# GpSimd's gathers written out without a loop, with their indices read from the whole index tile

## The chip, the cores and the metric

The kernel runs on one core of one Trainium2 chip. The metric is the device time of one execution in microseconds (us), and where several executions were timed the median of them is given. The profile is one more execution, taken by the hardware profiler; its times count from the first instruction of the core. The engines in it are PE (TensorE matmuls), PEld (TensorE weight loads), DVE (VectorE), ACT (ScalarE), POOL (GpSimd) and SP (SyncE, which only issues transfers here).

## The reference

A recommendation model's tower over 2048 rows. Each row has 26 indices, one for each of 26 tables of 64 floats a line; what follows works on the gathered lines.

```python
e = jnp.stack([tbl_0[ids[:, 0]], ..., tbl_25[ids[:, 25]]], axis=1)   # 2048 x 26 x 64
x = layer_norm(dense_t @ Wd.T, gd, bd)
y = layer_norm(jnp.einsum('bnd,ed->bne', e, Ws), gs, bs)
y = layer_norm(jnp.einsum('bne,pn->bep', y, Wsi), gsi, bsi)
T = jnp.concatenate([x[:, None, :], jnp.swapaxes(y, 1, 2)], axis=1)  # 33 features a row
Z = jnp.einsum('bnd,bmd->bnm', T, T)
z = layer_norm(Z[:, TRIL_I, TRIL_J] @ Wl.T, gl, bl) * mask
h = jnp.concatenate([z, dense_t], axis=1)
h = jnp.maximum(h @ W_top1 + b_top1, 0.0)
h = jnp.maximum(h @ W_top2 + b_top2, 0.0)
return h @ W_top3
```

## The kernel before

The 2048 rows are cut into 16 tiles of 128 rows, one row to a partition. A tile is cut into four units of 32 rows for the work after the gather, and four tiles make a supertile, for which the last layers are computed at once. Each engine has a program of its own, and semaphores tie the programs together; the order on each engine is written by hand.

**The gathers** are GpSimd's whole work after some constants. `ids` holds all indices, 128 x 16 x 26. For each tile GpSimd waits until the tile two before it has been written out of the same buffer (`s_sw`, two buffers `emb`), copies the tile's 26 columns of indices from `ids` into a small tile `idx` (L435), waits for that copy, and issues 26 indirect transfers (L441), one a table, each of which fetches 128 lines of 64 floats into `emb`. The first two tiles are written out, the other fourteen stand in a loop of seven passes with two tiles each. The gathers of a tile count in four groups of 8, 6, 6 and 6 tables (`TAB0`, `s_gat`).

**What follows on each tile:** for each of the four groups TensorE waits for the group, transposes it (L547) and multiplies it (L556), VectorE gets from that the variance of each line, and after the fourth group VectorE scales the whole tile (L1154). SyncE writes the scaled tile to memory and reads it back by units. For each unit then TensorE, ScalarE and VectorE form the 33 features and their products (L1169 is VectorE's scaling of the features). TensorE runs the transposes six units (`LEAD`) ahead of the features, and its steps for a unit stand in one fixed order, so a wait for a group of gathers holds up whatever stands behind it. The last layers of a supertile are spread over TensorE's steps for the units of the next one; those of the last supertile come alone at the end. TensorE, ScalarE, VectorE and SyncE have loops of their own, of which nothing is changed.

Of the kernel before, what the change touches and what calls it, by code (L numbers as in the profile page):

```python
# [8 lines left out]
I32 = mybir.dt.int32  # L9
# [6 lines left out]
NTAB, D = 26, 64  # L16
# [6 lines left out]
P = 128  # L23

TILE = 128
NTILE = ROWS // TILE
# [51 lines left out]
def interaction_tower(nc, a, out):  # L78
# [5 lines left out]
    with ExitStack() as ctx:  # L84
        ctx.enter_context(nc.allow_non_contiguous_dma(reason="bias vectors, once"))

        def sb(name, shape, dt=F32):
            return ctx.enter_context(nc.sbuf_tensor(name, shape, dt))
# [4 lines left out]
        def sem(name):  # L93
            return ctx.enter_context(nc.semaphore(name))
# [52 lines left out]


        ids = sb("ids", [P, NTILE, NTAB], I32)
        idx = [sb(f"idx{i}", [P, NTAB], I32) for i in range(2)]  # L150
        emb = [sb(f"emb{i}", [P, NTAB * D]) for i in range(2)]
        emb_t = [sb(f"emb_t{i}", [P, 512]) for i in range(2)]
        prod = [sb(f"prod{i}", [P, 512]) for i in range(2)]
# [51 lines left out]
        s_ld = {n: sem(f"ld_{n}") for n in ("ws", "wd", "wsi", "vec", "gsi", "w1", "w2", "w3", "b1", "b2",  # L205
                                            "gl", "bl", "wl", "dense")}
        s_ids = sem("ids_loaded")
        s_idx = sem("tile_ids_ready")
        s_begun = sem("gather_tiles_begun")
        s_gat = [[sem(f"gathered{i}_{u}") for u in range(4)] for i in range(2)]  # L210
        s_sw = [[sem(f"scaled_written{i}_{h}") for h in range(2)] for i in range(2)]
        s_xl = [sem(f"unit_loaded{u}") for u in range(UPT)]
# [196 lines left out]
        @block.gpsimd  # L409
        def _(pool):  # L410
            nc.gpsimd.memset(ident[:], 0.0).then_inc(s_const, 1)
            nc.gpsimd.memset(group_mask[:], 1.0).then_inc(s_const, 1)
            nc.gpsimd.memset(ones[:], 1.0).then_inc(s_const, 1)
            nc.gpsimd.memset(mean_e[:], 1.0 / E_DIM).then_inc(s_const, 1)
            nc.gpsimd.memset(mean_o[:], 1.0 / MAXD).then_inc(s_const, 1)
            nc.gpsimd.memset(mean_p[:], 1.0 / PROJ).then_inc(s_const, 1)
            nc.gpsimd.memset(gbd[:], 0.0).then_inc(s_const, 1)
            nc.gpsimd.memset(wp[0][:], 0.0).then_inc(s_const, 1)
            nc.gpsimd.memset(wp[1][:], 0.0).then_inc(s_const, 1)
            pool.wait_ge(s_const, 9)  # L420
            nc.gpsimd.affine_select(out=ident[:], in_=ident[:], compare_op=ALU.not_equal, fill=1.0, base=0,
                                    pattern=[[-1, P]], channel_multiplier=1).then_inc(s_const, 1)

            nc.gpsimd.affine_select(out=group_mask[:], in_=group_mask[:], compare_op=ALU.is_ge, fill=0.0, base=0,
                                    pattern=[[-NTAB, BPG]], channel_multiplier=1).then_inc(s_const, 1)
            pool.wait_ge(s_const, 11)
            nc.gpsimd.affine_select(out=group_mask[:], in_=group_mask[:], compare_op=ALU.is_ge, fill=0.0,
                                    base=NTAB - 1, pattern=[[NTAB, BPG]], channel_multiplier=-1
                                    ).then_inc(s_const, 1)

            def gather(tile, parity, earlier):
                if not isinstance(earlier, int) or earlier > 0:
                    for h in range(2):
                        pool.wait_ge(s_sw[parity][h], 16 * earlier)
                nc.gpsimd.tensor_copy(idx[parity][:], ids[:, tile, :]).then_inc(s_idx, 1)  # L435
                pool.wait_ge(s_idx, tile + 1)

                pool.sem_inc(s_begun, 1)
                for u in range(4):
                    for n in range(TAB0[u], TAB0[u + 1]):  # L440
                        nc.gpsimd.indirect_dma_start(  # L441
                            emb[parity][:, n * D:(n + 1) * D], None, tables[n],
                            bass.IndirectOffsetOnAxis(ap=idx[parity][:, n:n + 1], axis=0),
                        ).then_inc(s_gat[parity][u], 16)

            pool.wait_ge(s_ids, 16)
            gather(0, 0, 0)
            gather(1, 1, 0)
            with pool.Fori(1, NTILE // 2) as h:
                gather(2 * h, 0, h)  # L450
                gather(2 * h + 1, 1, h)

# [833 lines left out]
```

## Time and profile before

| | us |
|---|---|
| median of 3 runs | 718.17 |
| the 3 runs | 716.62, 718.17, 721.18 |
| span of the profiled execution, first to last instruction | 713.3 |
| GpSimd busy in the span | 444.8 |
| TensorE's matmuls busy in the span | 575.0 |
| VectorE busy in the span | 441.4 |

The profiled execution is known by its span; the median of the runs is 4.9 us above that, which is the time that a run has around its span. Busy shares are means over the whole span. GpSimd's gathers end at 582 us, and for the rest of the span it has nothing to do.

### The profile page before, as it was taken

What the parts mean: (1) busy time and instruction counts of PE and PEld (TensorE: products, weight loads), DVE (VectorE), ACT (ScalarE), POOL (GpSimd) and SP (SyncE); (2) the same over time, 40 slices, a digit from 0 to 9 for tenths busy, and PEclk for the clock granted to TensorE, in tenths of its full rate; (3) what the DMA queues carried; (4) which work ended last, traced back from release to release, by engine and by line L of the source; (5) the groups of instructions that cost most, each with busy time, mean ns of one, the idle gap of its engine ahead of it and who ended that gap; (6) DMA issues with size and microseconds to landing.
All of it is one profiled execution on the core that took longest, in us unless ns stands there. A gap on an engine that the chain in (4) does not pass through costs nothing.

```text
span 713.3 us, 15910 instructions
## 1 busy us (share of the span) xinstructions
PE 575.0 (81%) x6229; PEld 372.8 (52%) x6229; DVE 441.4 (62%) x831; ACT 298.7 (42%) x519; POOL 444.8 (62%) x448
## 2 busy tenths in 40 slices
PE   2784889675758586978696997995859999979988
PEld 1562556454545455655554665673636665544343
DVE  4247787864848465868485774885857858760020
ACT  0421254443425344546343555563435556631212
POOL 6778777777777777777777777777777740000000
PEclk9996699797979898999797998998989999989999
DMA  7335142515151765151517651425166514025000
GB/s 172 114 87 115 24 100 47 118 26 120 24 118 25 162 150 125 26 121 24 121 26 158 153 123 29 97 48 119 26 145 156 120 33 97 2 43 127 1 0 0
DMA packets 95575, 59.19 MB, mean 83 GB/s; under 512 B 67132, under 2 KB 83132, under 8 KB 95516
## 3 DMA queue, kind: packets, MB, share of 16 engines
q1 hardware_dynamic: 78404, 39.65, 25.9%
q0 software_dynamic: 13312, 13.66, 9.9%
q10 hardware_dynamic: 3800, 5.02, 2.2%
q8 instruction: 46, 0.75, 0.4%
q14 instruction: 13, 0.11, 0.0%
HBM read 37.83 MB, written 20.46 MB: 82 GB/s over the span
## 4 chain that ended last, share of the span: by engine, by line
POOL 44%; PE 22%; issue 16%; DVE 9%; DMA 4%; ACT 4%; SPq 1%; POOLq 0%; DVEq 0%; ACTq 0%
POOL emb L441 44%; PE ps_gm L556 2%; DMA scaled_d<-emb 1%; PE ps_a L678 1%; PE ps_a L668 1%; PE ps_b L678 1%; DVE v L1160 1%; PE ps_b L668 1%; PE ps_q L569 1%; DVE mov L1169 1%; DMA gram<-in_L_rec_Wd 1%; PE ps_a L661 1%; ACT sq L850 1%; PE ps_b L686 1%; PE ps_y L668 1%
## 5 line engine op out<-in xcount | busy, mean ns | idle before, releaser
L441 POOL DMA_INDIRECT emb<-in_tbl,idx x416 | 437.8, 1052 | 135.0 <-issue 121.6
L1160 DVE TENSOR_REDUCE v<-sq 128x32 f32<-128x1024 f32 x64 | 78.0, 1219 | 53.3 <-ACT sq L850 47.0
L547 PE MATMUL ps_tr<-ident,emb 128*128 128x128 f32 x208 | 40.1, 313 | 77.8 <-DMA emb<-in_tbl,idx 73.5
L547 PEld LDWEIGHTS ps_tr<-ident,emb 128*128 128x128 f32 x208 | 27.9, 159 | 114.4 <-DMA emb<-in_tbl,idx 89.3
L556 PE MATMUL ps_gm<-gbd,emb_t 128*128 128x128 f32 x416 | 70.1, 314 | 19.1 <-ACT emb_t L824 18.6
L569 PE MATMUL ps_q<-wbd,xe 104*128 104x128 f32 x512 | 83.6, 315 | 2.3 <-DMA xe<-scaled_d 2.0
L847 ACT COPY cen<-ps_y 128x1024 f32<-128x1024 f32 x64 | 64.7, 1011 | 43.9 <-PE ps_y L588 38.2
L1169 DVE TENSOR_TENSOR mov<-cen,r 128x1024 f32<-128x1024 f32 x64 | 78.5, 1226 | 2.2
L569 PEld LDWEIGHTS ps_q<-wbd,xe 104*128 104x128 f32 x512 | 73.6, 222 | 5.5 <-issue 3.0
L824 ACT COPY emb_t<-ps_tr 128x512 f32<-128x512 f32 (+1 forms) x64 | 32.3, 505 | 97.3 <-PE ps_tr L547 96.8
L556 PEld LDWEIGHTS ps_gm<-gbd,emb_t 128*128 128x128 f32 x416 | 60.2, 219 | 23.6 <-ACT emb_t L824 22.0
L1137 DVE TENSOR_TENSOR prod<-ps_gm,emb 128x512 f32<-128x512 f32 (+1 forms) x64 | 37.6, 588 | 52.8 <-PE ps_gm L556 52.2
L850 ACT ACTIVATE sq<-ps_y 128x1024 f32<-128x1024 f32 x64 | 66.1, 1033 | 0.0
L598 PE MATMUL ps_r<-mov,cen 128*32 128x34 f32 x4096 | 59.8, 211 | 2.9 <-DVE mov L1174 1.4
L588 PE MATMUL ps_y<-qt,wp 128*128 128x512 f32 x124 | 62.0, 624 | 0.0
L598 PEld LDWEIGHTS ps_r<-mov,cen 128*32 128x32 f32 x4096 | 50.3, 120 | 20.0 <-issue 13.6
L1174 DVE TENSOR_TENSOR mov<-mov,xt 128x16 f32<-128x16 f32 x128 | 18.7, 186 | 56.9 <-ACT mov L854 51.8
L578 PE MATMUL ps_y<-select,bias_t 96*128 96x512 bf16 x128 | 40.9, 402 | 0.0
L1140 DVE TENSOR_REDUCE var_b<-prod 128x8 f32<-128x512 f32 (+1 forms) x64 | 37.5, 586 | 2.2
L854 ACT ACTIVATE mov<-r 128x32 f32<-128x32 f32 x64 | 17.0, 266 | 50.2 <-DVE r L1165 50.2
L588 PEld LDWEIGHTS ps_y<-qt,wp 128*128 128x128 f32 x124 | 25.6, 206 | 22.1 <-issue 17.8
L1205 DVE TENSOR_TENSOR wl_low<-wl_low 128x512 f32<-128x512 f32 x12 | 8.3, 692 | 43.9 <-ACT wl_low L888 43.6
(201 smaller groups left out, 791.5 us busy)
## 6 DMA issues: line engine op xcount, KB each, us to landing
scaled_d<-emb SPq DMA_DIRECT2D x32, 416.0 KB, 4.9
xe<-scaled_d SPq DMA_DIRECT2D x64, 208.0 KB
emb<-in_tbl,idx POOLq DMA_INDIRECT x416
gram_d<-gram SPq DMA_DIRECT2D x16, 256.0 KB
gram<-in_r_dense_t ACTq DMA_DIRECT2D x1, 2048.0 KB, 10.7
gram_d<-gram SPq DMA_DIRECT2D x16, 128.0 KB
f_sb<-gram_d SPq DMA_DIRECT2D x8, 256.0 KB
f_sb<-gram_d SPq DMA_DIRECT2D x12, 98.0 KB
```

The lines of the kernel that those rows point to most:

```text
L441: nc.gpsimd.indirect_dma_start(emb[parity][:, n * D:(n + 1) * D], None, tables[n], bass.IndirectOffsetOnAxis(ap=idx[parity][:, n:n + 1], a ...
L547: last = tr(ps_tr[:, m * P:(m + 1) * P], emb[par][:, c0:c0 + P], ident[:])
L556: last = mm(ps_gm[:, m * P:(m + 1) * P], emb_t[f % 2][:, m * P:(m + 1) * P], gbd[:], start=True, stop=True)
L569: last = mm(ps_q[:, g * P:(g + 1) * P], xe[u][:, g * P:(g + 1) * P], wbd[:].rearrange("r j p -> r (j p)"), start=True, stop=True)
L578: mm(ps_y[:, a_, :], bias_t[:], select[:].rearrange("k b p -> k (b p)"), start=True, stop=False)
L588: last = mm(ps_y[:, a_, :], wp[a_][:], qt[k % 2][:], start=False, stop=True)
L598: last = mm(ps_r[PROJ * j:PROJ * (j + 1), 2 * g + a_, :], cen[k % 2][:, a_, g, j, :], mov[k % 2][:, a_, g, j, :], start=True, stop=True, t ...
L847: cp(cen[k % 2][:], both).then_inc(s_c, 1)
L850: nc.scalar.activation(sq[:], both, ACT.Square).then_inc(s_sq, 1)
L1137: tt(prod[f % 2][:, 0:w], ps_gm[:, 0:w], emb[par][:, TAB0[u] * D:TAB0[u] * D + w], ALU.mult).then_inc(s_gmr, 1)
L1160: nc.vector.tensor_reduce(v2[:], sq[:].rearrange("e a g j p -> e (a g j) p"), AX.X, ALU.add).then_inc(s_v2, 1)
L1169: tt(m[:, :, 0:PROJ], cen[p][:].rearrange("e a g j p -> e (a g j) p"), r2[:].rearrange("e a g j -> e (a g j)").unsqueeze(2).to_broadcast([ ...
```

## The change

GpSimd's loop over the tiles becomes a Python loop, so that all 416 gathers are written out. The copy of the tile's indices into `idx`, the semaphore that tells of it, and the wait for that semaphore are gone, and so is `s_begun`, for which nobody waits. Each gather takes its indices from the column of `ids`. The wait for the buffer (`s_sw`) stays, now ahead of the first gather of a tile instead of ahead of the copy. The other engines' programs are as before.

```diff
-        idx = [sb(f"idx{i}", [P, NTAB], I32) for i in range(2)]
...
-        s_idx = sem("tile_ids_ready")
-        s_begun = sem("gather_tiles_begun")
...
                 if not isinstance(earlier, int) or earlier > 0:
                     for h in range(2):
                         pool.wait_ge(s_sw[parity][h], 16 * earlier)
-                nc.gpsimd.tensor_copy(idx[parity][:], ids[:, tile, :]).then_inc(s_idx, 1)
-                pool.wait_ge(s_idx, tile + 1)
-
-                pool.sem_inc(s_begun, 1)
                 for u in range(4):
                     for n in range(TAB0[u], TAB0[u + 1]):
                         nc.gpsimd.indirect_dma_start(
                             emb[parity][:, n * D:(n + 1) * D], None, tables[n],
-                            bass.IndirectOffsetOnAxis(ap=idx[parity][:, n:n + 1], axis=0),
+                            bass.IndirectOffsetOnAxis(ap=ids[:, tile, n:n + 1], axis=0),
                         ).then_inc(s_gat[parity][u], 16)

             pool.wait_ge(s_ids, 16)
             gather(0, 0, 0)
             gather(1, 1, 0)
-            with pool.Fori(1, NTILE // 2) as h:
+            for h in range(1, NTILE // 2):
                 gather(2 * h, 0, h)
                 gather(2 * h + 1, 1, h)
```

On GpSimd, before, the loop's body stands for two tiles, and after the loop's return comes the end of the program (`scaled_written0_1` and its like are `s_sw`, `tile_ids_ready` is `s_idx`):

```order
L435 ISA [waits scaled_written0_1,scaled_written0_0]
L435 COPY idx<-ids 128x26
L436 REGISTER_ALU
L441 DMA emb<-in_tbl,idx 128x64 [waits tile_ids_ready]
L441 DMA emb<-in_tbl,idx 128x64 x25
L435 ISA [waits scaled_written1_1,scaled_written1_0]
L435 COPY idx<-ids 128x26
L436 REGISTER_ALU
L441 DMA emb<-in_tbl,idx 128x64 [waits tile_ids_ready]
L441 DMA emb<-in_tbl,idx 128x64 x25
L449 REGISTER_ALU
L449 COMPARE_AND_BRANCH
```

On GpSimd now, from the first gather of all (which waits for `ids`) to tile 3, after which the same pair of rows repeats for each tile:

```order
L434 DMA emb<-in_tbl,ids 128x64 [waits ids_loaded]
L434 DMA emb<-in_tbl,ids 128x64 x51
L434 DMA emb<-in_tbl,ids 128x64 [waits scaled_written0_1,scaled_written0_0]
L434 DMA emb<-in_tbl,ids 128x64 x25
L434 DMA emb<-in_tbl,ids 128x64 [waits scaled_written1_1,scaled_written1_0]
L434 DMA emb<-in_tbl,ids 128x64 x25
```

The copies, the register instructions, the branch and the waits for the copies are gone, and the gathers stand back to back; the order of the gathers is the same.

## Rows read from the trace of the kernel before

**Rows 1.** The chain that ended last, from the page: shares of the span.

```profile
POOL 44%; PE 22%; issue 16%; DVE 9%; DMA 4%; ACT 4%; SPq 1%; POOLq 0%; DVEq 0%; ACTq 0%
```

**Rows 2.** POOL's groups: busy us, mean ns; idle before, by releaser.

```profile
L441 POOL DMA_INDIRECT emb<-in_tbl,idx x416 | 437.8, 1052 | 135.0 <-issue 121.6 <-POOL idx L435 13.1 <-DMA scaled_d<-emb 0.3
L435 POOL COPY idx<-ids 128x26 int32 x14 | 4.7, 336 | 0.1
```

**Rows 3.** POOL in order of time, first tile: start, us, operation, [idle before].

```profile
4.30 0.20 POOL L435 COPY idx<-ids 128x26 int32<-128x26 int32 x1 [1.42 <-DMA ids<-in_ids]
5.45 1.12 POOL L441 DMA_INDIRECT emb<-in_tbl,idx  x1 [0.95 <-POOL idx L435]
6.88 0.94 POOL L441 DMA_INDIRECT emb<-in_tbl,idx  x1 [0.31 <-issue]
```

**Rows 4.** The same view where tiles meet: 3 to 4 (the loop returns), 12 to 13, 10 to 11.

```profile
148.53 0.94 POOL L441 DMA_INDIRECT emb<-in_tbl,idx  x1 [0.30 <-issue]
149.48 0.21 POOL L435 COPY idx<-ids 128x26 int32 x1
150.50 1.98 POOL L441 DMA_INDIRECT emb<-in_tbl,idx  x1 [0.81 <-POOL idx L435]
...
473.82 0.21 POOL L435 COPY idx<-ids 128x26 int32 x1
474.84 0.97 POOL L441 DMA_INDIRECT emb<-in_tbl,idx  x1 [0.81 <-POOL idx L435]
...
400.99 0.81 POOL L435 COPY idx<-ids 128x26 int32 x1
402.61 0.97 POOL L441 DMA_INDIRECT emb<-in_tbl,idx  x1 [0.81 <-POOL idx L435]
```

**Rows 5.** PE's waits for gathers, the last three, in order of time.

```profile
490.28 1.12 PE L547 MATMUL ps_tr<-ident,emb 128*128 128x128 f32 x4 [7.70 <-DMA emb<-in_tbl,idx]
512.76 0.55 PE L547 MATMUL ps_tr<-ident,emb 128*128 128x128 f32 x3 [1.53 <-DMA emb<-in_tbl,idx]
527.70 1.11 PE L547 MATMUL ps_tr<-ident,emb 128*128 128x128 f32 x4 [7.20 <-DMA emb<-in_tbl,idx]
```

**Rows 6.** Busy time by stretch: PE, PEld, DVE, ACT, POOL, then clock and DMA.

```profile
435.00:527.70 92.70, 73.35 (x937) 50.60 (x937) 67.84 (x116) 45.37 (x80) 71.54 (x68) 0.91 0.34 71
527.70:635.00 107.30, 100.51 (x1334) 64.22 (x1336) 78.82 (x139) 61.27 (x108) 41.49 (x43) 0.97 0.38 82
635.00:713.30 78.30, 71.99 (x230) 30.77 (x230) 7.05 (x12) 14.46 (x23) 0.00 (x0) 0.98 0.19 39
```

**Rows 7.** The last gather of tile 14's first group: its landing, from the chain.

```profile
522.86 4.79 DMA emb<-in_tbl,idx
```

**Rows 8.** DVE and POOL in order of time, operations that run beside each other.

```profile
400.52 1.23 DVE L1169 TENSOR_TENSOR mov<-cen,r 128x1024 f32<-128x1024 f32 x1
...
519.85 1.89 DVE L1154 TENSOR_TENSOR emb<-emb,rs_b 128x1664 f32<-128x1664 f32 x1 [0.29 <-ACT rs_b L830]
519.95 2.61 POOL L441 DMA_INDIRECT emb<-in_tbl,idx  x1 [0.30 <-issue]
...
268.71 1.89 DVE L1154 TENSOR_TENSOR emb<-emb,rs_b 128x1664 f32<-128x1664 f32 x1 [0.29 <-ACT rs_b L830]
269.62 1.80 POOL L441 DMA_INDIRECT emb<-in_tbl,idx  x1 [0.30 <-issue]
```

**Rows 9.** Where POOL's sequencer met a landing, and tile 3's copy.

```profile
105.35 0.94 POOL L441 DMA_INDIRECT emb<-in_tbl,idx  x1 [0.30 <-DMA scaled_d<-emb]
...
113.29 0.21 POOL L435 COPY idx<-ids 128x26 int32 x1
```

**Rows 10.** PE at the return of its loop, and DVE's longest idle time on issue.

```profile
435.68 0.90 PE L547 MATMUL ps_tr<-ident,emb 128*128 128x128 f32 x3 [3.13 <-issue]
529.74 0.33 DVE L1174 TENSOR_TENSOR mov<-mov,xt 128x16 f32<-128x16 f32 x2 [4.99 <-issue]
```

## The prediction

> **What bounds the kernel now.** I read the chain that ended last first. It gives POOL 44% of the span, twice as much as any other engine, and 16% to issue [rows 1]. The groups then show that this POOL time is the gathers: 416 of 1.052 us on average, 437.8 us busy, and 135.0 us idle just before them, of which 121.6 us is issue and 13.1 us is the wait for the copy of the indices [rows 2]. So a gather costs 0.94 us and a gap of 0.30 us [rows 3], some are longer, and there is no row in which a gather waits for anything slower than that. (The 0.3 us put down to a scaled tile's landing is one gap of the usual length, at 105.35 us [rows 9]: the landing only fell into it.) From 5.45 us to the end of tile 15 GpSimd runs at its own pace.
>
> Next I asked how long that pace sets the end. TensorE waits for gathers many times, the last three at 490.28, 512.76 and 527.70 us, there for 7.70, 1.53 and 7.20 us [rows 5]. The last is the first group of tile 14, whose eighth gather starts at 522.86 and lands 4.79 us later [rows 7]. From 527.7 on TensorE waits for no gather any more: it is busy 100.5 of 107.3 us, then 72.0 of 78.3 us [rows 6]. So up to 527.7 the gathers are the path, and the 185.6 us after it are TensorE's fixed tail. What counts is how much earlier the 372nd gather (14 tiles of 26, and 8) is issued.
>
> TensorE can use that: a group that comes earlier by s moves TensorE by s as long as the steps before it also move, all but the length of the wait. They do, since the earlier waits are for gathers of earlier tiles, which move by a joint (below) less for each tile between, and 7.20 us of slack stands at the last wait.
>
> **The change part by part.** *The joints.* Between two tiles the next gather starts 1.02 us after the last gather's end: the copy of 0.21 us, then 0.81 us until the first gather that waits for it [rows 4]. Two gathers that follow one another have 0.30 us between them [rows 3]. A joint becomes an ordinary gap, so 0.72 us goes at each of the 14 joints up to tile 14: 10.1 us. The first gather of a tile now carries the wait for the buffer itself. The row nearest to it is the one at 105.35 us: the landing of tile 1's scaled rows was met 8 us ahead of tile 3's copy at 113.29 us [rows 9], so GpSimd's sequencer passes that wait while gathers that it has already issued still run. Behind that wait stand all later gathers, for whom TensorE waits; its cover is those 8 us, of which the change uses up two joints and the first gather's gain, 1.8 us. I cost it at nothing; were the cover gone, each joint would have 0.81 us instead of 0.30.
>
> *The four long copies.* The 14 copies with the register tile number take 4.7 us, 0.336 us on average [rows 2], against 0.21 us for most; four long ones, as the 0.81 us at 400.99 [rows 4], hold 1.7 us more than the usual length between them. That one ended at 401.80, when VectorE's L1169 beside it ended (400.52 + 1.23 = 401.75) [rows 8]. A gather in its place would start 0.30 us after the gather before, and would be held in the same way for what is left of VectorE's instruction. Going through the four I get 0.66 us left, and 1.1 us saved; bounds 0 and 1.7.
>
> What held the copy also holds gathers. Beside VectorE's scaling (L1154, 1.89 us) the gather that starts 0.10 us after it takes 2.61 us, and one that starts 0.91 us after it takes 1.80 us; both end 0.82 us after the scaling [rows 8]. The Trainium skill (SBUF — State Buffer, Who interferes with whom) says that a VectorE instruction with two inputs in SBUF contends with a GpSimd instruction that reads SBUF, and that in a probe such a tensor_tensor did not stall a DMA issued from GpSimd. By the probe only the copies would be held, the long copies' 1.7 us would go whole and the next term would be nil, 12.2 us in all; the 2.61 us speak against it for gathers that read their indices, and the measurement decides.
>
> *The phase.* Every tile's scaling meets a gather. Of the 13 scalings of tiles 1 to 13, ten meet one that starts at most 0.27 us after them (as at 519.95), three meet it 0.91 us after or later (as at 269.62) [rows 8]. If the scalings stay where they are relative to the tile before, gathers now start 0.72 us earlier against them. In the ten, the held gather is then the next, 0.53 us further into the scaling and so held 0.53 us less: 5.3 us. In the three it is held 0.72 us more: 2.2 us. That nets 3.1 us, with -2.2 and +5.3 as bounds. VectorE's other instructions shift too and may undo it, so I take half, 1.5 us.
>
> *The first gather.* The indices land, the copy starts at 4.30 and the first gather at 5.45 us [rows 3]. A gather that waits for the landing itself needs most of the 0.81 us that it needed after a copy, so it starts near 5.05: 0.4 us saved, bounds 0 and 1.15.
>
> *The loop.* The joint at which the loop returns (149.48 to 150.50) is 1.02 us, as is the one inside a pass (473.82 to 474.84) [rows 4]. So the return costs nothing, and leaving it out gains nothing. The Trainium skill (Runtime: NRT & Kernel Launch, Instruction fetch mechanics) says that a taken branch to code outside the fetched window stalls until that code has come. TensorE's 3.13 us on issue at its loop's return [rows 10] look like that. Were it so here, the six returns ahead of tile 14 would give 6 x 3.13 = 18.8 us more; the equal joints say that it isn't, so I give it nothing.
>
> *The sum:* 10.1 + 1.1 + 1.5 + 0.4 = 13.1 us. The profiled span goes from 713.3 to 700.2 us. The median of the runs stands 4.9 us above that span, so 718.2 becomes 705.1 us.
>
> **The rivals.** *The wait for the buffer takes the copy's place.* If a gather that carries a wait cannot be issued ahead, each joint keeps 0.81 us, and only the copy goes: 14 x 0.21 = 2.9 us, with 1.1 and 0.4 as before 4.4 us, 713.8 us. For it speaks that the 0.81 us after the copy are mostly the way from a met wait to a started gather; against it, that the wait is met 8 us early [rows 9].
>
> *TensorE takes over earlier.* If its steps between 490 and 527 us are too long, the group's 13 us find it unready. It can't move beyond its slack, but the slack at the last wait is 7.20 us on top of what the earlier waits move [rows 5], and its clock in that stretch was 0.91 with 79% busy, against 0.97 with 94% busy after it [rows 6], so work packed closer was not run at a lower clock. If it lost half of the gain, 711.6 us.
>
> *Code that is run once starves GpSimd, and the kernel gets slower.* The 416 gathers are now all new code, while the loop's 52 were run seven times. The first 52 gathers ran through without a gap over 0.31 us other than at the copies, so at most one stall for each 52 gathers could be hidden from that view, six in the 320 others ahead of the point. At 3.13 us each [rows 10] that is 18.8 us, 723.9 us; at the 4.99 us of VectorE's longest 29.9 us, 735 us. It decides from 13.1 / 6 = 2.2 us a stall. Against it: a sequencer that runs 8 us ahead [rows 9] covers either. The same section of the Trainium skill says that straight code is fetched ahead in blocks of 256 instructions at a cost that is mostly hidden; by that this rival costs nothing.
>
> That the change doesn't do what it says is excluded: the copies are gone from GpSimd's listing, and nothing else moved.
>
> **How the numbers follow.** The forecast, 705 us, gets 0.80. The wait in the copy's place gets 0.09, TensorE taking over 0.05, starved code or any dearer gather 0.06 (a gather dearer by 13.1 / 372 = 0.035 us would eat the gain; nothing in the rows asks for it). The forecast's own bounds: 10.1 + 1.7 + 5.3 + 1.15 = 18.3 us, 699.9 us, and 10.1 + 0 - 2.2 + 0 = 7.9 us, 710.3 us. To hold 8 in 10 I let the range reach into the next cases, 700 to 713 us. One per cent, about what a measurement of this kernel can tell from no change, is 7.2 us. Faster by more than that (under 711.0) are nearly all of the forecast and a part of the case with TensorE: 0.83. Within it lie the wait, the rest of that case and milder dear gathers: 0.13. Slower: 0.04.
>
> **What would show it.** No copies on GpSimd; gaps of 0.30 us at all joints and the first gather near 5 us; the first group of tile 14 seen by TensorE some 13 us earlier, still with several us of waiting; and 185.6 us from there to the end. Gaps of 0.81 us at joints mean the first rival, no wait of TensorE at that group the second, long gaps inside tiles the third. I am wrong if gathers take longer than 0.94 us where VectorE holds nothing, or if the sum of the held time in gathers, some 45 us now (416 x 1.052 less 416 x 0.944), grows by more than the joints give.

## The result, and the profile after

The changed kernel took 709.2 us (median of 4 runs, 705.07 to 712.51), the kernel before 719.67 us beside it (4 runs, 716.62 to 726.29): ratio 0.9858, 95% interval 0.9815 to 0.9901, faster by 10.5 us. Timed again on another occasion with more runs it was 706.05 against 719.8 us, 0.9811 (0.9781 to 0.9842), 13.8 us. The forecast was 13.1 us and 705.1 us.

The two profiled executions stand closer together, 713.3 and 710.8 us, and that has to be read first. A run's time here is 1.7 us more than its span (712.51 us for the changed kernel's profiled run), so the profile of before belongs to an execution of some 715 us, shorter than that kernel's median, and the profile after is the longest of its four runs. A second profile of the changed kernel, called again below, has a span of 704.1 us.

The chain on the page after, then POOL's group after (first profile), which answer to [rows 1, 2]:

```profile
POOL 54%; PE 18%; issue 16%; DVE 6%; ACT 3%; DMA 3%; DVEq 0%; SPq 0%; ACTq 0%; POOLq 0%
...
L434 POOL DMA_INDIRECT emb<-in_tbl,ids x416 | 444.9, 1070 | 128.1 <-issue 126.2
```

The copies are gone and the idle time before gathers fell from 135.0 to 128.1 us, but the gathers' busy time rose, from 437.8 to 444.9 us. The same group in the second profile:

```profile
L434 POOL DMA_INDIRECT emb<-in_tbl,ids x416 | 440.2, 1058 | 128.1 <-issue 125.2 <-DMA ids<-in_ids 1.6 <-DMA scaled_d<-emb 1.2
```

POOL in order of time after, at the first gather, where tile 4 begins (147.09) and where tile 13 begins (467.98), as in [rows 3, 4]:

```profile
4.53 1.10 POOL L434 DMA_INDIRECT emb<-in_tbl,ids  x1 [1.65 <-DMA ids<-in_ids]
...
145.84 0.94 POOL L434 DMA_INDIRECT emb<-in_tbl,ids  x1 [0.30 <-issue]
147.09 0.95 POOL L434 DMA_INDIRECT emb<-in_tbl,ids  x1 [0.30 <-issue]
...
466.73 0.94 POOL L434 DMA_INDIRECT emb<-in_tbl,ids  x1 [0.30 <-issue]
467.98 1.49 POOL L434 DMA_INDIRECT emb<-in_tbl,ids  x1 [0.30 <-issue]
```

A joint, the place where two tiles meet, is now a gap like any other; of all 415 gaps none is longer than 0.32 us. The first gather starts at 4.53 instead of 5.45 us.

TensorE's wait for tile 14's first group, which answers to the last of [rows 5], in the first and in the second profile after:

```profile
521.21 1.11 PE L540 MATMUL ps_tr<-ident,emb 128*128 128x128 f32 x4 [7.31 <-DMA emb<-in_tbl,ids]
```

```profile
515.93 1.11 PE L540 MATMUL ps_tr<-ident,emb 128*128 128x128 f32 x4 [5.71 <-DMA emb<-in_tbl,ids]
```

It comes 6.5 and 11.8 us earlier than 527.70, and TensorE still waits there. What follows, by busy time (PE, PEld, DVE, ACT, POOL, clock, DMA), in the first and the second profile after and in that of before:

```profile
521.21:710.80 189.59, 176.01 (x1560) 97.17 (x1560) 85.70 (x150) 75.68 (x131) 42.26 (x42) 0.95 0.30 63
```

```profile
515.93:704.10 188.17, 175.25 (x1560) 96.10 (x1560) 85.80 (x150) 75.72 (x131) 42.68 (x42) 0.96 0.30 64
```

```profile
527.70:713.30 185.60, 172.50 (x1560) 94.99 (x1560) 85.87 (x150) 75.73 (x131) 41.49 (x43) 0.97 0.30 64
```

The tail has the same instructions on TensorE, and its length goes with the granted clock. Before's profile had the shortest tail.

The start of the 372nd gather can be taken apart: the first gather's start, the gaps and copies up to it, 371 times 0.944 us (the median gather), and what these gathers took beyond 0.944 us, the held time. The table gives this for each kernel's profile, worked out from POOL's instructions in order of time; the last two columns are how many of VectorE's feature scalings (L1169 before) and how many of the tiles' scalings (L1154 before) held a gather by more than 0.05 us (13 where the last of them held the 372nd itself). Of these runs, again and two_copies have that gather held for 1.7 us more, which comes after its start and is not in the table, though TensorE waits for it too.

| profile | first gather | gaps and copies | held | 372nd starts | feature scalings | tile scalings |
|---|---|---|---|---|---|---|
| before | 5.45 | 125.4 | 41.8 | 522.86 | 32 | 14 |
| after | 4.53 | 113.8 | 47.8 | 516.38 | 39 | 14 |
| again | 4.51 | 113.7 | 41.7 | 510.05 | 37 | 13 |
| written_out_copy_kept | 5.35 | 126.0 | 42.6 | 524.22 | 34 | 14 |
| copy_unwaited | 4.59 | 116.7 | 46.3 | 517.75 | 37 | 14 |
| two_copies | 5.73 | 128.9 | 44.2 | 529.08 | 38 | 13 |
| rs_psum_before | 5.29 | 125.4 | 31.0 | 511.91 | 37 | 0 |
| rs_psum | 4.44 | 113.7 | 29.2 | 497.54 | 40 | 0 |
| one_input_before | 5.46 | 124.4 | 9.7 | 489.82 | 0 | 0 |
| one_input_after | 4.47 | 113.8 | 7.4 | 475.85 | 0 | 0 |

### The profile page after: what moved, and what is told of

Read it like the earlier page. It is cut to its first block, busy times and chain, and to the rows that moved or that the text cites. A ratio compares the mean times of both kernels' runs of the same rounds, so it can differ in the third digit from the quotient of the medians.

```text
span 710.8 us, 15828 instructions
## 1 busy us (share of the span) xinstructions
PE 575.9 (81%) x6229; PEld 372.7 (52%) x6229; DVE 440.5 (62%) x831; ACT 299.4 (42%) x519; POOL 446.9 (63%) x432
## 4 chain that ended last, share of the span: by engine, by line
POOL 54%; PE 18%; issue 16%; DVE 6%; ACT 3%; DMA 3%; DVEq 0%; SPq 0%; ACTq 0%; POOLq 0%
POOL emb L434 54%; DMA emb<-in_tbl,ids 2%; DVE v L1153 2%; PE ps_b L661 1%; PE ps_b L671 1%; PE ps_a L661 1%; PE ps_a L671 1%; PE ps_q L562 1%; PE ps_y L661 1%; PE ps_a L654 1%; PE ps_r L591 1%; DVE mov L1162 1%; ACT sq L843 1%; PE ps_b L679 1%; PE ps_gm L549 1%
## 5 line engine op out<-in xcount | busy, mean ns | idle before, releaser
L434 POOL DMA_INDIRECT emb<-in_tbl,ids x416 | 444.9, 1070 | 128.1 <-issue 126.2
L549 PEld LDWEIGHTS ps_gm<-gbd,emb_t 128*128 128x128 f32 x416 | 60.9, 222 | 22.6 <-ACT emb_t L817 20.7
L1167 DVE TENSOR_TENSOR mov<-mov,xt 128x16 f32<-128x16 f32 x128 | 18.7, 186 | 50.0 <-ACT mov L847 42.6
```

Source lines behind the costliest of these rows:

```text
L434: nc.gpsimd.indirect_dma_start(emb[parity][:, n * D:(n + 1) * D], None, tables[n], bass.IndirectOffsetOnAxis(ap=ids[:, tile, n:n + 1], axi ...
L549: last = mm(ps_gm[:, m * P:(m + 1) * P], emb_t[f % 2][:, m * P:(m + 1) * P], gbd[:], start=True, stop=True)
```

## The experiments

**again** is the changed kernel once more.

> The changed kernel once more. Theory (joints): the ratio to the kernel before comes out near 0.985 again, 10 to 12 us less; the 372nd gather starts 5 to 13 us earlier than before's 522.86 us, with joints of 0.30 us; the time for which VectorE holds gathers (42.0 us up to there before, 48.6 us in the first profile of the changed kernel) lies anywhere from 40 to 49 us, because it hangs on where gathers and VectorE's instructions happen to meet. Rival (the joints were given back for good): the held time is 48 us or more again, the gather 6 us earlier, and the ratio nearer 0.99.

706.05 us, 0.9811 (0.9781 to 0.9842), 13.8 us less than before and so a little more than expected. The 372nd gather starts at 510.05 us, 12.8 earlier than before, and the held time is 41.7 us, or 43.4 us with the hold of the 372nd itself. So the 47.8 us of the first profile are no fixed price of the change: from one execution to another the held time of the same kernel moves by 4 us or more. The rival falls.

**written_out_copy_kept** writes out the loop and changes nothing else.

> Only the loop is written out; each tile's copy and the wait for it are kept. Theory: nothing, within 2 us of the kernel before, joints of 1.02 us as before, the 372nd gather within 3 us of 522.86. Rival (the loop's return and its register instructions were what cost): 8 to 11 us faster, as the whole change.

```diff
-            with pool.Fori(1, NTILE // 2) as h:
+            for h in range(1, NTILE // 2):
                 gather(2 * h, 0, h)
                 gather(2 * h + 1, 1, h)
```

717.47 us, 0.9975 (0.9950 to 0.9999): 1.8 us less, at the limit of what can be told from nothing. POOL's joint of tiles 3 and 4 in order of time:

```profile
149.59 0.21 POOL L435 COPY idx<-ids 128x26 int32<-128x26 int32 x1
150.61 0.97 POOL L441 DMA_INDIRECT emb<-in_tbl,idx  x1 [0.81 <-POOL idx L435]
```

That is the 1.02 us of [rows 4] without any loop to return. The gain of the whole change is not the loop's.

**copy_unwaited** puts a copy back into the changed kernel, on which no gather depends.

> The changed kernel with a copy of the tile's indices put back at each joint, which no gather waits for (the gathers still read the whole tile of indices). Theory: a joint is the copy's 0.21 us and an ordinary gap or two, 0.5 to 0.8 us in place of 0.30 and 1.02, so 3 to 7 us slower than the changed kernel at most, and at least 4 us of the gain stays. Rival (the copy is the cost, not the wait): all of the 10 us goes.

```diff
+                if tile >= 2:
+                    pool.wait_ge(s_idx, tile - 1)
+                nc.gpsimd.tensor_copy(idx[parity][:], ids[:, tile, :]).then_inc(s_idx, 1)
                 for u in range(4):
                     for n in range(TAB0[u], TAB0[u + 1]):
                         nc.gpsimd.indirect_dma_start(
```

709.86 us, 0.9858 (0.9832 to 0.9883), 3.8 us more than again. The one wait that stays for a copy is for that of two tiles before. The joint of tiles 0 and 1, and that of tiles 12 and 13, in order of time on POOL:

```profile
37.01 0.21 POOL L436 COPY idx<-ids 128x26 int32<-128x26 int32 x1
37.38 0.97 POOL L439 DMA_INDIRECT emb<-in_tbl,ids  x1 [0.16 <-issue]
...
469.02 1.04 POOL L436 COPY idx<-ids 128x26 int32<-128x26 int32 x1
470.23 0.97 POOL L439 DMA_INDIRECT emb<-in_tbl,ids  x1 [0.16 <-issue]
```

After a copy that isn't waited for the gather starts 0.16 us later, and most joints are 0.38 us, less than I had expected; three are about 1 us because VectorE held the copy. So the copy itself costs under 0.1 us beyond an ordinary gap, where it isn't held. Most of the gain is the wait, together with the instruction that carries it. In the trace of before the wait for the copy stands not on the gather but on an instruction of GpSimd's sequencer between the two, L438, which also counts `s_begun` up; copy_unwaited has neither:

```profile
L438 POOLq EVENT_SEMAPHORE  x16: 17/17/17, 4.5 to 547.5; - x16
```

**two_copies** keeps the copy and the wait and does both twice; GpSimd's loop is written out, too.

> The gathers written out, with the copy and its wait kept and then both a second time at each joint. Theory (a copy that is waited for costs its gap at each of the 14 joints and 1:1 at the end): a joint goes from 1.02 us to somewhere between 1.5 us (a second copy starts as fast as the first) and 2.05 us (it needs the 0.81 us that a gather needs), so the kernel is 7 to 14 us slower than before. Rival (TensorE or the tail sets the end): within 3 us of before.

```diff
                 nc.gpsimd.tensor_copy(idx[parity][:], ids[:, tile, :]).then_inc(s_idx, 1)
-                pool.wait_ge(s_idx, tile + 1)
+                pool.wait_ge(s_idx, 2 * tile + 1)
+                nc.gpsimd.tensor_copy(idx[parity][:], ids[:, tile, :]).then_inc(s_idx, 1)
+                pool.wait_ge(s_idx, 2 * tile + 2)
...
-            with pool.Fori(1, NTILE // 2) as h:
+            for h in range(1, NTILE // 2):
```

725.32 us, 1.0078 (1.0047 to 1.0109): 5.6 us slower by the ratio, less than the 7 to 14 that I had expected. POOL in order of time, tiles 0 and 1:

```profile
38.08 0.22 POOL L435 COPY idx<-ids 128x26 int32<-128x26 int32 x1
38.36 0.20 POOL L437 COPY idx<-ids 128x26 int32<-128x26 int32 x1
39.38 0.97 POOL L443 DMA_INDIRECT emb<-in_tbl,idx  x1 [0.81 <-POOL idx L437]
```

The second copy, which waits for the first, starts 0.06 us after its end; the gather needs 0.81 us after the second. Most joints are 1.29 us. So a copy that waits for a copy is cheap; dear is the gather behind the instruction that waits. The direction is as expected, and the end moves with the joints and the held time: the 372nd gather is 6.2 us later than before.

That a gather comes late after any wait that was only just met is not so. The first gather of the changed kernel waits itself, for the indices; their transfer, from the first profile after, with the time from issue to landing:

```profile
0.82 0.46 SPq L368 DMA_DIRECT2D ids<-in_ids  x1
...
DMA to landing us min/median/max: 3.4/3.4/3.4
```

They landed at 4.2 us, and the gather began at 4.53 us, 0.3 us later. So what costs 0.81 us may be that the wait stands on an instruction ahead of the gather, or that this one counts `s_begun` up, or that it waits for a copy on the same engine. No run keeps the copy and lets the gather itself wait for it, so this stays open; that the 0.72 us of a joint go with the copy, its wait and L438 together is shown.

**rs_psum** puts the factors of the tile's scaling into the unused end of the variance products' bank, so that the scaling reads one input from SBUF. TensorE waits for the scaling before it writes the next tile's products.

> The changed kernel with the factors of VectorE's scaling of a tile in PSUM (in the unused end of the bank of the variance products) in place of SBUF, so that the scaling has one input in SBUF. Theory (a gather that starts beside a VectorE instruction with two SBUF inputs is held until it ends): the gathers beside the scaling take 0.94 us, the 19 us that it holds up to the 372nd gather go, the gather starts 12 to 20 us earlier than in the changed kernel, and the kernel is 8 to 19 us faster than it, less what TensorE can't take up. Rival (the scaling's length or its writes hold them, not its second input): the 2.4 to 2.6 us rows stay and the time is that of the changed kernel.

```diff
-        rs_b = sb("rs_b", [P, NTAB])
+        rs_b = ps_gm[:, 512 - NTAB:]
...
                 if f > 0:
                     pe.wait_ge(s_gmr, UPP * H + f)
+                if f > 0 and f % UPT == 0:
+                    pe.wait_ge(s_sc, 2 * H + f // UPT)
...
             pe.wait_ge(s_gmr, NUNIT)
+            pe.wait_ge(s_sc, NTILE)
...
```

691.92 us, 0.9595 (0.9562 to 0.9627), 14.1 us less than again: faster than both kernels. VectorE and POOL in order of time, at a feature scaling (493.95) and the tile's scaling (498.66):

```profile
493.95 1.23 DVE L1165 TENSOR_TENSOR mov<-cen,r 128x1024 f32<-128x1024 f32 x1
494.09 1.90 POOL L434 DMA_INDIRECT emb<-in_tbl,ids  x1 [0.31 <-issue]
...
496.29 0.94 POOL L434 DMA_INDIRECT emb<-in_tbl,ids  x1 [0.30 <-issue]
497.54 0.94 POOL L434 DMA_INDIRECT emb<-in_tbl,ids  x1 [0.30 <-issue]
498.66 1.89 DVE L1150 TENSOR_TENSOR emb<-emb,ps_gm 128x1664 f32<-128x1664 f32 x1 [0.26 <-ACT ps_gm L826]
498.79 0.94 POOL L434 DMA_INDIRECT emb<-in_tbl,ids  x1 [0.30 <-issue]
```

The scaling is as long as in [rows 8], the gather starts 0.13 us after it and takes 0.94 instead of 2.61 us. No tile's scaling holds a gather any more. The feature scaling, whose inputs are both in SBUF still, holds its gather until 0.81 us after its own end. The scaling's second input in SBUF is the cause of its holds.

**rs_psum_before** is the kernel before with that edit alone.

> The kernel before, with the scaling's factors in PSUM and nothing else. Theory (joints and held time add up): the 19 us held by the scaling go, 12 to 15 us faster than before (0.98), and some 10 to 13 us slower than the changed kernel with the factors in PSUM (691.9 us). Rival (only one of the two gains can be had, since TensorE bounds below some 700 us): as fast as that one, within 4 us.

701.88 us, 0.9729 (0.9689 to 0.9768): 18.9 us faster than before, more than I had expected, and 10.0 us slower than rs_psum. So the change is worth 10 us there too (the two were timed on different occasions, at 0.9729 and 0.9595 of the kernel before), and the two gains add up within some 5 us.

**one_input_before** and **one_input_after** take the second SBUF input from the feature scalings as well: both products become reductions over an axis of one element. They leave out the multiplications by the reciprocal deviations, so only their times and traces are of use.

> The kernel before, with VectorE's two large products with two SBUF inputs replaced by reductions over an axis of one element, which have one input and about the same length. It leaves out the multiplications by the reciprocal deviations of the gathered lines and of the features. Theory: of 42 us held up to the 372nd gather less than 8 stay; the gather starts near 487 us, and the kernel takes 680 to 690 us.

> The changed kernel with the same two replacements (the same multiplications left out). Theory: with little left to hold gathers the joints give their own size and little else: the 372nd gather starts 10.5 to 12 us earlier than in the kernel before with the same replacements, both profiles alike in held time within 2 us; at the end 8 to 12 us, since TensorE's waits for gathers (73 us in the changed kernel) are by then down to some 30 us. Rival (the gathers' pace no longer sets the end there): less than 5 us between the two.

```diff
-                    tt(e, e, rs_b[:].unsqueeze(2).to_broadcast([P, NTAB, D]), ALU.mult).then_inc(s_sc, 1)
+                    nc.vector.tensor_reduce(emb[c % 2][:], emb[c % 2][:].unsqueeze(2), AX.X, ALU.add).then_inc(s_sc, 1)
...
-                tt(m[:, :, 0:PROJ], cen[p][:].rearrange("e a g j p -> e (a g j) p"),
-                   r2[:].rearrange("e a g j -> e (a g j)").unsqueeze(2).to_broadcast([P, UNIT, PROJ]), ALU.mult)
+                nc.vector.tensor_reduce(m[:, :, 0:PROJ], cen[p][:].rearrange("e a g j p -> e (a g j) p").unsqueeze(3),
+                                        AX.X, ALU.add)
```

683.28 us (0.9474, 0.9436 to 0.9513) and 673.57 us (0.9340, 0.9293 to 0.9387). The held time falls to 9.7 us, where less than 8 was expected, and to 7.4 us, most of it from the start of the kernel. The 372nd gather is 14.0 us earlier with the change: 1.0 of the first gather, 10.6 of gaps and copies, 2.3 of held time, so more than the 10.5 to 12 expected. At the end 9.7 us are left of them. TensorE's waits for gathers, in the view of waits (total us, times, longest), of one_input_before and one_input_after:

```profile
PE ps_tr L547 <- DMA emb<-in_tbl,idx: 41.2, 22, 5.5
```

```profile
PE ps_tr L540 <- DMA emb<-in_tbl,ids: 18.7, 10, 5.6
```

In the second the last such wait ends at 382.77 us:

```profile
382.77 0.66 PE L540 MATMUL ps_tr<-ident,emb 128*128 128x128 f32 x4 [1.53 <-DMA emb<-in_tbl,ids]
```

From there on the gathers no longer set TensorE's pace. That is the rival of TensorE taking over, and of these profiles only this one shows it.

## Why the prediction held, step by step

**What bounds the kernel:** right. The gathers' pace sets the time up to tile 14's first group, where TensorE waits 7.20 us before and 7.31 and 5.71 us after, and then comes a tail with the same instructions, 189.6 and 188.2 us where I had left it at 185.6.

**The joints:** right, 10.1 us. Each went from 1.02 to 0.30 us, and the wait for the buffer in the copy's place costs nothing that any gap shows.

**The four long copies:** 1.1 us forecast. Gaps and copies fell by 11.7 us, so the joints' 10.1 and 1.6 beside them. What of VectorE's hold moved onto gathers is in the held time and can't be told apart there.

**The first gather:** 0.4 us forecast, 0.92 us measured. I had taken the way from a met wait to a started gather, 0.81 us, from the joints; it was 0.3 us from the landing of the indices to the gather that waits for them. So the joints' 0.81 us is not the way from any met wait, on which the first rival rested, too.

**The phase:** this step failed. I had forecast 1.5 us less held time, from gathers that start 0.72 us earlier against the tiles' scalings; the profiles show 6.0 us more and, with the hold of the 372nd gather, 1.6 us more. The tiles' scalings did give some back, 0.7 to 0.9 us: they held 19.5 us before, 18.8 and 18.6 us after. But the feature scalings, to which the term gave no size, held 22.6 and 20.2 us up to the 372nd gather instead of 16.5. Nor did the tiles' scalings meet the gathers at another phase by a shift of 0.72 us: in again ten of the 13 still meet one 0.10 to 0.28 us after their start and three at 0.90 us or later, as before; in the first profile eight do so within 0.27 us and five at 0.39 us or later. The rows of rs_psum show why, and so do these of the kernel before, VectorE and POOL in order of time ahead of the scaling at 519.85 [rows 8]:

```profile
515.10 1.23 DVE L1169 TENSOR_TENSOR mov<-cen,r 128x1024 f32<-128x1024 f32 x1
...
515.98 1.16 POOL L441 DMA_INDIRECT emb<-in_tbl,idx  x1 [0.30 <-issue]
...
517.45 0.94 POOL L441 DMA_INDIRECT emb<-in_tbl,idx  x1 [0.30 <-issue]
...
518.70 0.95 POOL L441 DMA_INDIRECT emb<-in_tbl,idx  x1 [0.30 <-issue]
```

A held gather ends a fixed 0.81 us after VectorE's feature scaling (517.14 and 516.33 us here); from there gathers start every 1.25 us, and VectorE's next instructions up to the tile's scaling take nearly the same time each time (516.33 to 519.85 us here, 495.18 to 498.66 in rs_psum). So a hold sets the two engines to one another anew, and what a joint had moved is forgotten. Where nothing is held this is gone: in one_input_before and one_input_after only four and three of the 13 scalings meet a gather within 0.28 us of their start. What changes is how many of the feature scalings meet a gather's start: 32 before, 39 and 37 after. Whether the shorter joints make that number larger or it only varies is open: two_copies, with longer joints, has 38.

**From the span to the time:** I took the 4.9 us between the profiled span and the median as time around the span. It is 1.7 us; the other 3 us were an execution shorter than the median, with a tail at a clock of 0.97 where the later ones had 0.95 and 0.96. In written_out_copy_kept, with the joints of before, the group comes at 529.15 us and the tail is 189.6 us long. As both kernels' medians were compared, the size of the gain was not touched by that.

**The sum:** 13.1 us forecast, 10.5 and 13.8 us measured in two comparisons. In the profile of again, 11.7 us of gaps and copies and 0.9 us of the first gather, less 1.6 us of held time, are some 11 us; TensorE sees the group 11.8 us earlier. In the first profile after, with 6.0 us more held, it is 6.5 us. The first gather and the copies gave 1 us more than their terms, the phase 3.1 and 7.5 us less than its own. So the joints carry the forecast, and that the total came out as near as it did is partly luck: the held time and the tail's clock move by some us from one execution to another.

**The rivals:** the wait for the buffer in the copy's place is refuted by the gaps; TensorE taking over shows only when the holds are gone as well; code that is run once starves nobody, as no gap is over 0.32 us in 416 written-out gathers. That the loop's return costs nothing is shown by the joints of written_out_copy_kept; by its time it is 1.8 us, with an interval from 0.1 to 3.6 us.

On the held gathers, for which the Trainium skill was weighed: SBUF — State Buffer, Who interferes with whom, says that an instruction of VectorE with two SBUF inputs contends with a GpSimd instruction that reads SBUF, and that holds here for gathers, which read their indices: 2.61 us with the second input in SBUF, 0.94 us with it in PSUM. The probe told there, in which a tensor_tensor did not stall a DMA from GpSimd, doesn't carry over to them.

## What to carry to other kernels

On an engine whose pace sets the time, look at the gaps between its instructions before the instructions: here a copy of 0.2 us made its joint 0.7 us longer, of which the copy itself was under 0.1 us and the rest came with the wait and the instruction that carried it; the fifteen joints were some 1.5% of the kernel. A gain that is made of moved phases should be costed at nothing with its bounds kept, since holds between two engines set them to one another anew. When an engine's instructions are longer beside another engine's, find the operand that they share: moving 26 columns to PSUM was worth at least as much as the change studied.

## What the runs showed of the hardware

A gather of 128 lines of 64 floats occupies GpSimd for 0.94 us, and the next follows after 0.30 us. A gather behind an instruction that waits for a copy follows that copy after 0.81 us; a gather that itself waited for a landing began 0.3 us after it (one case in each profile after); a copy follows a copy that it waits for after 0.06 us. A gather or a copy on GpSimd that starts within one of VectorE's scalings with two inputs in SBUF is held until that ends (a gather to about 0.82 us after it, a copy to 0.05 us after it), by up to 1.7 us at a time; one that began 0.02 us after a tile's scaling, in two_copies, took 0.94 us all the same. The scalings of tiles and features held gathers for 38.8 us in the whole profile of before, and for 45.1 and 42.4 us in those after. With one of the inputs in PSUM (the tile's scaling in rs_psum), or with a reduction in its place (one_input_before and one_input_after), no gather is held.
